# Four graph attention layers: the subtraction for the low part of layer 2's values moves from GpSimd to VectorE, with a new order of work on all engines

## The edit

`val_lo2` is made by VectorE and no longer by GpSimd. ScalarE makes layer 0's norm ahead of the four exponentials of layer 3. In VectorE's list the subtraction stands behind the dot products and behind the reciprocals of layers 2 and 1, directly ahead of `att_lo2`; the semaphore `val2_lo_done` goes away, as the later `att2_lo_done` covers it. The lists of all engines are put in another order, turn boundaries lie elsewhere (graph indices shift by one for part of the work, `OLDEST` goes from 7 to 6), the PSUM banks are shared among other tiles, and loads and preparations of weights at the start stand in other places. What is computed for a graph stays the same, operation by operation.

```diff
-OLDEST = 7
+OLDEST = 6
...
-        ps_prod3b = ps_v0b = ps_v2a = bank("bank0")
-        ps_y1 = ps_z2 = ps_att2 = ps_rows3 = ps_z3 = ps_v1b = ps_vfc = bank("bank1")
...
+        ps_mask = ps_mix3b = bank("bank0")
+        ps_y1 = ps_prod3a = ps_v1a = ps_v2a = bank("bank1")
...
@@ def _(pool): @@
-                if g2:
-                    pool.wait_ge(val2_hi_done, g2.count())
-                    pool.tensor_tensor(val_lo2[:], h2[:], val_hi2[:].bitcast(F32), ALU.subtract).then_inc(val2_lo_done, 1)
...
@@ def _(dve): @@
+                if g1:
+                    dve.wait_ge(norm0_done, g1.count())
...
+                    dve.tensor_tensor_reduce(junk_a[:], h0[:], v_b[0][:, 0, :], 1.0, 0.0, ALU.mult, ALU.add, s0[:, g1.slot, 0:1]).then_inc(dots0a_done, 1)
+                if g2:
+                    dve.tensor_tensor_reduce(sc1[:], ps_z1[:, 0:P], m_nat[:, g2.ring, :], -1.0, 3.0e38, ALU.add, ALU.min, mn1[:, g2.slot, :]).then_inc(max1_done, 1)
+                if g3:
+                    dve.reciprocal(rc2[:, g3.slot, :], sm2[:, g3.slot, :]).then_inc(recip2_done, 1)
+                if g1:
+                    dve.tensor_tensor_reduce(junk_b[:], h0[:], v_b[0][:, 1, :], 1.0, 0.0, ALU.mult, ALU.add, s0[:, g1.slot, 1:2]).then_inc(dots0b_done, 1)
+                if g6:
+                    dve.scalar_tensor_tensor(out=x3[:, g6.ring, :], in0=ps_y4[:], scalar=rc4[:, g6.slot, :], in1=x3[:, g6.ring, :], op0=ALU.mult, op1=ALU.add).then_inc(out_sum_done, 1)
...
+                    dve.reciprocal(rc1[:, g2.slot, :], sm1[:, g2.slot, :]).then_inc(recip1_done, 1)
+                if g3:
+                    dve.wait_ge(val2_hi_done, g3.count())
+                    dve.tensor_tensor(val_lo2[:], h2[:], val_hi2[:].bitcast(F32), ALU.subtract)
                 if g3:
                     dve.wait_ge(att2_hi_done, g3.count())
                     dve.tensor_tensor(att_lo2[:], ps_att2[:, 0:P], att_hi2[:].bitcast(F32), ALU.subtract).then_inc(att2_lo_done, 1)
...
@@ def _(pe): @@
                 if g2:
                     pe.wait_ge(att2_lo_done, g2.count())
-                    pe.wait_ge(val2_lo_done, g2.count())
                     mix(ps_y2, att_hi2, att_lo2, val_hi2, val_lo2).then_inc(mix2_done, 1)
...
+                if g3:
+                    product(ps_prod3a, hT_hi3, hT_lo3, 3, w_hi[3], w_lo[3], 3, 0, C)
                 if g4:
                     product(ps_prod4, h4_hi_b, h4_lo_b, 1, w_hi[4], w_lo[4], 5, 0, C4)
                 if g4:
                     product(ps_prod4, h4_hi_b, h4_lo_b, 2, w_hi[4], w_lo[4], 6, 0, C4)
+                if g2:
+                    pe.wait_ge(attn2_done, g2.count())
+                    pe.transpose(ps_att2[:, 0:P], sc2[:], eye[:]).then_inc(att2_turn_done, 1)
                 if g0:
                     pe.wait_ge(dots0b_done, g0.count())
                     pe.transpose(ps_z0[:, 0:P], s0[:, g0.slot, 0:1].broadcast_to([P, P]), eye[:]).then_inc(z0_row_done, 1)
-                if g2:
-                    pe.wait_ge(attn2_done, g2.count())
-                    pe.transpose(ps_att2[:, 0:P], sc2[:], eye[:]).then_inc(att2_turn_done, 1)
...
@@ def _(act): @@
+                if g0:
+                    act.wait_ge(shift0_done, g0.count())
+                    act.activation(h0[:], x0[:, g0.slot, :], ACT.Relu, scale=rstd0[:, g0.slot, :], bias=nm0[:, g0.slot, :]).then_inc(norm0_done, 1)
```

More of the change, by code:

```diff
@@ L357, in _, with turn @@
         def _(sp):
-            def turn(g0, g1, g2, g3, g4, g5, g6, g7):
-                if g0 and g0.first:
-                    sp.dma_start(x2[:], a0.rearrange("n x -> x n").broadcast_to([P, 2 * F])).then_inc(a0_load_done, 16)
-                if g0 and g0.first:
-                    sp.dma_start(x3[:], in_chunks(w0)).then_inc(w0_load_done, 16)
+            def turn(g0, g1, g2, g3, g4, g5, g6):
                 if g0 and g0.first:
@@ L423, in turn @@
                 if g3 and g3.first:
[L424 to L441, removed]
+                    sp.dma_start(val3b[:], in_chunks(w4)[:, 5, :]).then_inc(w4_loaded, 16)
+                if g6:
+                    sp.wait_ge(out_sum_done, g6.count())
+                    sp.dma_start(g6.row(out), x3[:, g6.ring, :]).then_inc(out_store_done[g6.ring], 16)
                 if g0:
@@ new lines, in turn @@
+                if g2 and g2.first:
+                    sp.dma_start(bias4[:], in_all_partitions(b4, F)).then_inc(b4_load_done, 16)
+                if g0 and g0.first:
+                    sp.dma_start(x2[:], a0.rearrange("n x -> x n").broadcast_to([P, 2 * F])).then_inc(a0_load_done, 16)
+                if g0 and g0.first:
+                    sp.dma_start(att3[:].rearrange("p h n -> p (h n)"), in_chunks(w1)[:, 3, :]).then_inc(w1_loaded, 16)
+                if g2 and g2.first:
+                    sp.dma_start(val3a[:], in_chunks(w4)[:, 4, :]).then_inc(w4_loaded, 16)
@@ L460, in turn @@
+                if g3 and g3.first:
+                    sp.dma_start(a4_b[:, 0, :], in_all_partitions(as4.rearrange("h f -> (h f)"), F)).then_inc(rows4_loaded, 16)
+                if g0 and g0.first:
+                    with nc.allow_non_contiguous_dma(reason="64 floats, once"):
+                        ins = sp.dma_start(afc_f[:], afc.rearrange("x (k o) -> o (x k)", k=2))
+                    ins.then_inc(consts_loaded, 16)
                 if g1 and g1.first:
+                    sp.wait_ge(pool_setup_done, 4)
+                    sp.wait_ge(v1_dots_done, 8)
@@ L499, in score_rows, with turn @@
                 return mm
-            def turn(g0, g1, g2, g3, g4, g5, g6, g7):
+            def turn(g0, g1, g2, g3, g4, g5, g6):
+                if g0 and g0.first:
+                    pe.wait_ge(consts_loaded, 48)
+                    pe.wait_ge(v0_dots_done, 8)
+                    in_all_rows(ps_v0b, v_f[0], 1)
                 if g0 and g0.first:
@@ L509, in turn @@
                 if g0 and g0.first:
-                    pe.wait_ge(consts_loaded, 48)
-                    pe.wait_ge(v0_dots_done, 8)
-                    in_all_rows(ps_v0a, v_f[0], 0).then_inc(pe_setup_done, 1)
+                    pe.wait_ge(dve_setup_done, 1)
+                    in_all_rows(ps_v2a, v_f[2], 0).then_inc(pe_setup_done, 1)
                 if g0 and g0.first:
-                    in_all_rows(ps_v0b, v_f[0], 1).then_inc(pe_setup_done, 1)
-                if g0 and g0.first:
-                    pe.wait_ge(dve_setup_done, 1)
                     in_all_rows(ps_v2b, v_f[2], 1)
-                if g1 and g1.first:
-                    in_all_rows(ps_v2a, v_f[2], 0).then_inc(pe_setup_done, 1)
+                if g3:
+                    pe.wait_ge(d3_lo_done, g3.count())
+                    pe.wait_ge(s3_spread_done, g3.count())
+                    pe.matmul(ps_z3[:], stat[:], mov[:].rearrange("p h n -> p (h n)"), start=True, stop=True).then_inc(z3_sum_done, 1)
+                if g3:
+                    product(ps_prod3a, hT_hi3, hT_lo3, 2, w_hi[3], w_lo[3], 2, 0, C)
                 if g4:
@@ L543, in turn @@
                     product(ps_prod4, h4_hi_a, h4_lo_a, 3, w_hi[4], w_lo[4], 3, 0, C4)
+                if g4:
+                    pe.wait_ge(h4b_lo_done, g4.count())
+                    product(ps_prod4, h4_hi_b, h4_lo_b, 0, w_hi[4], w_lo[4], 4, 0, C4)
                 if g2:
@@ L547, in turn @@
                     pe.transpose(ps_z2[:, 0:P], s2[:, g2.slot, 0:1].broadcast_to([P, P]), eye[:]).then_inc(z2_row_done, 1)
-                if g4:
-                    pe.wait_ge(h4b_lo_done, g4.count())
-                    product(ps_prod4, h4_hi_b, h4_lo_b, 0, w_hi[4], w_lo[4], 4, 0, C4)
+                if g0 and g0.first:
+                    in_all_rows(ps_v0a, v_f[0], 0).then_inc(pe_setup_done, 1)
                 if g3:
                     product(ps_prod3b, hT_hi3, hT_lo3, 1, w_hi[3], w_lo[3], 1, 1, C)
-                if g3:
-                    product(ps_prod3b, hT_hi3, hT_lo3, 2, w_hi[3], w_lo[3], 2, 1, C)
+                if g0:
+                    pe.wait_ge(mask_le0_done, g0.count())
+                    pe.transpose(ps_mask[:, 0:P], m_le0[:], eye[:]).then_inc(mask_turn_done, 1)
                 if g1:
@@ L583, in turn @@
                 if g3:
-                    product(ps_prod3a, hT_hi3, hT_lo3, 3, w_hi[3], w_lo[3], 3, 0, C).then_inc(prod3a_3_done, 1)
+                    product(ps_prod3b, hT_hi3, hT_lo3, 2, w_hi[3], w_lo[3], 2, 1, C)
                 if g1:
@@ L619, in turn @@
                     mm.then_inc(att3_turn_done, 1)
-                if g4:
-                    pe.wait_ge(dots4b_done, g4.count())
-                    if g4.has_next(3):
-                        pe.wait_ge(mixT1_lo_done, g4.count(back=-3))
-                    pe.transpose(ps_z4[:, 0:P], s4[:, g4.slot, 0:1].broadcast_to([P, P]), eye[:]).then_inc(z4_row_done, 1)
+                if g0 and g0.first:
+                    in_all_rows(ps_v1a, v_f[1], 0).then_inc(pe_setup_done, 1)
                 if g1:
@@ L635, in turn @@
```

(224 more changed lines are left out.)

577 lines of the change are left out of this document (190 added, 387 removed).

## The program it belongs to

```python
def attend(h, W, a, adj, axis):          # layers 0 and 1; layer 3 has 4 heads, then 1 head
    Wh = h @ W
    e = leaky(s_i(Wh @ a1) + s_j(Wh @ a2))
    return softmax(where(adj, e, -big), axis) @ Wh

h = maximum(layernorm(x), 0); x = x + leaky(attend(h, W0, a0))
h = maximum(layernorm(x), 0); x = x + elu(attend(h, W1, a1))
h = maximum(layernorm(x), 0)             # layer 2: scores from h @ W_fc.T, values are h itself
f1, f2 = (h @ W_fc.T) @ a_1, (h @ W_fc.T) @ a_2
x = x + elu(softmax(where(adj, leaky(f1[:, :, None] + f2[:, None, :]), -big)) @ h)
h = maximum(layernorm(x), 0)             # layer 3: two GAT layers, 512 -> 4 x 256 -> 512
x = x + gat(elu(gat(h, W1, 4 heads)), W2, 1 head)
```

## Baseline

| what | value |
| --- | --- |
| median of 3 runs | 3303.39 us (3303.27 to 3304.97) |
| the profiled execution | 3304.32 us, span 3302.5 us |
| TensorE matmul busy | 3194.0 us, 97% |
| VectorE busy | 2768.2 us, 84% |
| ScalarE busy | 2512.0 us, 76% |
| GpSimd busy | 1662.8 us, 50% |
| chain that ended last | PE 80%, DVE 8%, ACT 6%, issue 4%, POOL 1% |

### Profiler output for the unedited kernel

One profiled execution on the slowest core, in us unless ns is written; L12 is line 12 of the kernel. 1 busy time (PEld: TensorE's weight loads), 2 busy tenths in 40 slices (PEclk: granted clock), 3 DMA queues, 4 the chain that ended last, 5 costly groups with the idle time before them and its releaser, 6 DMA issues.

```text
span 3302.5 us, 55578 instructions
## 1 busy us (share of the span) xinstructions
PE 3194.0 (97%) x17312; PEld 2624.6 (79%) x17312; DVE 2768.2 (84%) x8429; ACT 2512.0 (76%) x6552; POOL 1662.8 (50%) x2967
## 2 busy tenths in 40 slices
PE   3899999999999999999999999999999999999997
PEld 2688888888888888888888888888888888888886
DVE  6788888888888888888888888888888888888885
ACT  3677777777777777777777777777777777777774
POOL 5455455455545545545545545554554554554552
PEclk7999999999999999999999999999999999999998
DMA  3000000000000000000000000000000000000000
GB/s 126 26 23 26 23 27 26 23 26 26 23 26 23 26 26 23 26 26 23 26 23 26 26 23 26 25 23 27 23 26 27 23 26 27 22 26 23 26 19 17
DMA packets 60070, 88.90 MB, mean 27 GB/s; under 512 B 6624, under 2 KB 23136, under 8 KB 59776
## 3 DMA queue, kind: packets, MB, share of 16 engines
q1 hardware_dynamic: 59776, 85.35, 8.1%
HBM read 51.77 MB, written 33.55 MB: 26 GB/s over the span
## 4 chain that ended last, share of the span: by engine, by line
PE 80%; DVE 8%; ACT 6%; issue 4%; POOL 1%; DMA 0%; DVEq 0%; SPq 0%; ACTq 0%
PE ps_bank L476 17%; PE ps_bank L478 17%; PE ps_bank L477 17%; PE ps_bank L680 4%; PE ps_bank L601 4%; PE ps_bank L669 3%; PE ps_bank L612 3%; DVE sb_junk_b L1376 3%; ACT sb_h L790 3%; DVE sb_junk_a L1372 3%; PE ps_bank L497 2%; PE ps_bank L491 2%; PE ps_bank L490 2%; PE ps_bank L492 2%; PE ps_bank L660 2%
## 5 line engine op out<-in xcount | busy, mean ns | idle before, releaser
L1076 POOL TENSOR_TENSOR sb_val_lo<-sb_h,sb_val_hi 128x512 fp32r<-128x512 f32 x128 | 164.6, 1286 | 540.9 <-ACT sb_val_hi L793 540.9
L476 PE MATMUL ps_bank<-sb_w_hi,sb_hT_hi 128*128 128x512 f32 x1024 | 421.5, 412 | 0.0
L476 PE MATMUL ps_bank<-sb_w_hi,sb_mix_hi 128*128 128x512 f32 x1024 | 417.1, 407 | 2.0 <-DVE sb_mix_lo L1211 1.5
L478 PE MATMUL ps_bank<-sb_w_hi,sb_mix_lo 128*128 128x512 f32 x1024 | 406.4, 397 | 0.0
L477 PE MATMUL ps_bank<-sb_w_lo,sb_mix_hi 128*128 128x512 f32 x1024 | 404.9, 395 | 0.0
L478 PE MATMUL ps_bank<-sb_w_hi,sb_hT_lo 128*128 128x512 f32 x1024 | 404.9, 395 | 0.0
L477 PE MATMUL ps_bank<-sb_w_lo,sb_hT_hi 128*128 128x512 f32 x1024 | 403.4, 394 | 0.0
L1092 POOL TENSOR_TENSOR sb_h<-sb_x,sb_h 128x512 f32<-128x512 f32 x128 | 164.5, 1285 | 281.0 <-ACT sb_h L853 281.0
L1088 POOL TENSOR_TENSOR sb_sc<-sb_sc,sb_rc 128x512 f32<-128x512 f32 x128 | 133.4, 1042 | 331.1 <-DVE sb_rc L1172 331.1
L897 ACT ACTIVATE sb_h<-ps_bank 128x512 f32<-128x512 f32 x128 | 76.5, 598 | 248.0 <-PE ps_bank L478 248.0
L476 PE MATMUL ps_bank<-sb_w_hi,sb_h_hi_b 128*128 128x512 f32 x512 | 234.8, 459 | 0.0
(11 more groups left out here) (246 smaller groups left out, 10698.9 us busy)
## 6 DMA issues: line engine op xcount, KB each, us to landing
sb_x<-in_x SPq DMA_DIRECT2D x128, 256.0 KB, 2.6
out<-sb_x SPq DMA_DIRECT2D x128, 256.0 KB, 2.0
sb_adj_i<-in_adj SPq DMA_DIRECT2D x128, 64.0 KB, 2.0
sb_x<-in_w SPq DMA_DIRECT2D x3, 1024.0 KB, 5.7
sb_sc<-in_w SPq DMA_DIRECT2D x3, 256.0 KB, 6.2
sb_att<-in_w SPq DMA_DIRECT2D x3, 256.0 KB, 6.7
sb_val3a<-in_w SPq DMA_DIRECT2D x3, 256.0 KB, 5.9
sb_val3b<-in_w SPq DMA_DIRECT2D x3, 256.0 KB, 6.1
```

What stands on the lines that cost most here:

```text
L476: pe.matmul(dst[:], a, wh[:, k, q * F:(q + 1) * F], start=(k == 0), stop=False)
L478: return pe.matmul(dst[:], b, wh[:, k, q * F:(q + 1) * F], start=False, stop=(k == n - 1))
L1076: pool.tensor_tensor(val_lo2[:], h2[:], val_hi2[:].bitcast(F32), ALU.subtract).then_inc(val2_lo_done, 1)
```

## Timing with the edit

Run time went down by 2.3%.

| | before | after |
| --- | --- | --- |
| median of 4 runs | 3303.78 us (3303.27 to 3304.97) | 3227.97 us (3227.11 to 3229.30) |
| ratio, 95% interval | | 0.977 (0.9753 to 0.9787) |
| span of the profiled execution | 3302.5 us | 3227.5 us |
| TensorE on the chain that ended last | 80% | 97% |
| VectorE busy | 2768.2 us | 2715.6 us |

The change takes 75.8 us off, 2.3%. The two profiled spans differ by 75.0 us: the first output comes 4.0 us earlier, and between the first and the last output 70.9 us are saved. So nearly all of it is gained turn by turn.

The account below looks back on a forecast made before the run. TensorE was taken to set the pace, standing still about 0.55 us per turn. From 3303 us, 68 us of waits went off and 6 us of new waits came on: 3241 us, range 3222 to 3274.

Parts of the forecast that it names:

- TensorE sets the pace and stands still at one place per turn: Ahead of the transposes of layer 0's scores and layer 2's weights, TensorE was said to wait 0.15 and 0.51 us.
- the overlap stretches the dot: VectorE's last dot beside GpSimd's val_lo2: 1.67 us instead of 0.69, the extra 0.98 us read as mutual hindrance.
- the loss per turn: TensorE's waits at the two transposes: about 0.55 us per turn, times 124, so up to 68 us to gain.
- its estimate of 0.1 us for a transpose: Time of one small transpose on TensorE, estimated within the 0.51 us before layer 2's weights.
- New small waits of 0.05 us per turn: Behind the added subtraction, on the way to layer 2's mix and layer 0's weights: some 6 us in all.
- The start: The rebuilt start of the kernel, which happens once, was put at no difference.
- The strongest way to the other side: VectorE's 0.69 us subtraction delays TensorE in full each turn, giving 3320 us; slower had chance 0.07.
- the shorter dot and the earlier reciprocal: On VectorE, the dot falls to about 0.69 us and layer 2's reciprocal goes ahead of it.

## Afterwards

### Why the prediction was right, and what it missed

The main cause: GpSimd's subtraction ran beside VectorE's last dot product and held it up for 1 us in each turn (1661 ns on average instead of 691 for the same operation of layer 1; 673 ns after the change). TensorE waited for that dot and for the reciprocal queued behind it. When GpSimd was made to wait until the dot was done, with nothing else changed, the time fell from 3302.70 to 3225.97 us, as much as the whole change gave (3303.78 to 3227.97 us).

- That TensorE sets the pace and stands still at one place per turn, ahead of two small transposes, was right. After the change TensorE is 97% of the chain that ended last instead of 80%, and the waits of its weight loads ahead of the two transposes fall from 128 and 126 times to two each.
- That the overlap stretches the dot, and not the dot's own work, was right. The dot took 700 ns with the subtraction moved to VectorE in the old order, and as much with the subtraction kept on GpSimd but started later. With only the reciprocal put ahead of it, the dot started 0.25 us later against GpSimd, took 0.25 us less and again ended 0.55 us after GpSimd's end, so one was blocked by the other. The Trainium skill, page "SBUF — State Buffer", section "SBUF: two separate sides", says that VectorE and GpSimd share a pair of SBUF ports, for which a VectorE instruction with two SBUF inputs and a GpSimd instruction that reads SBUF compete, and that the one that starts first keeps the pair for its whole instruction and blocks the other. These traces agree: the dot has both inputs in SBUF; the output sum, with one in PSUM, took 0.74 us beside GpSimd and 0.75 without it; and where the dot started first, in the new order with the subtraction still on GpSimd, it kept its 0.67 us and GpSimd lost time instead. The one that starts second loses the time of the overlap but for 0.14 us, whichever it is: the dot 0.98 of 1.12 us before the change and 0.73 of 0.87 with the reciprocal ahead of it, GpSimd 0.04 of 0.18 us and in one turn 0.35 of 0.49. No run moved an input of the dot to PSUM, so that the place of the inputs decides is read from a comparison of different operations.
- The term of the sum that was mis-sized is the loss per turn. The prediction put it at 0.55 us and so the gain at 68 us; its estimate of 0.1 us for a transpose held (0.11). From the last matmul ahead of the two transposes to the next product it was 0.99 us before and 0.38 us after: 0.61 us. The move alone in the old order, and the wait on GpSimd alone, both shortened the period of a turn from 24.920 to 24.30 us, 0.62 us, and took 77 us off. The missing 0.06 us lie behind the second transpose: the product starts 0.09 us after it in a TensorE that has been standing still, and 0.03 us when it has not.
- New small waits of 0.05 us per turn were forecast behind the added subtraction, at layer 2's mix and at layer 0's weights. The size was met, the place was not, so the 6 us in the sum were luck: neither shows a wait in each turn after the change, and the move alone in the old order costs nothing. The new order brings the loss. A weight load of one of layer 3's products waits 0.2 us for VectorE in 126 turns, and the steps to its matmul and to the next one take 0.513 us together on average over 98 turns, where two steps usually take 0.465. The period is 24.343 us after the change and 24.349 with the new order and the subtraction still on GpSimd, but 24.297 with the move alone: 0.046 us, or some 6 us over the run. That this wait is the 0.046 us was read from the timeline and not tried by itself.
- The start was put at no difference. The first output came 4.0 us earlier after the change; it came 2.6 us earlier with the move alone. So of the 13 us between 3241 and 3227.97, some 9 are the loss per turn and 4 the start.
- The strongest way to the other side, that the subtraction delays TensorE by its full 0.69 us in each turn, did not show: VectorE was given 0.67 us and lost 1 us of blocked time, and its busy time fell from 2768.2 to 2715.6 us.
- The prediction counted the shorter dot and the earlier reciprocal as one gain, without a price for either. Putting the reciprocal ahead of the dot, alone, took 46.4 us off, as the wait for it was the longer one; but it does not add to the shorter dot, which removes that wait as well. Nor does the new order add to the move: the new order with the subtraction still on GpSimd took 71.0 us off and the move alone 77.1 us; the two together took 75.8 us, which by the intervals of the ratios cannot be told from the move alone.

### What to carry to other kernels

When one instruction takes far longer than its sisters of the same form (1661 ns against 691), look at what another engine runs beside it before moving work: one more wait on GpSimd, which put 1.3 us of work 1 us later, was worth as much as a move and a new order. The mean duration of a group of instructions was enough to find this case, and the timeline of all engines showed the partner. Two remedies for the same wait need not add up, so each should be timed alone; here the new order, beside the move, lengthened the turn by 0.046 us by a wait elsewhere.

### What was not expected of the hardware

That the blocking depends on which of the two starts first, to this degree: with the subtraction 0.17 us ahead the dot took 1.67 us, 0.42 us ahead 1.42 us, and 0.49 us behind the dot's start the dot took 0.67 us while GpSimd lost 0.04 us. With the subtraction only 0.18 us behind the dot's start GpSimd lost 0.35 us, and the dot still nothing.

And that a TensorE that stood still loses a little more than the wait: in each turn before the change the first product started 0.09 us after the transpose that had waited, and not 0.03. With the reciprocal ahead of the dot, where the first transpose waited and the second did not, it was the second that came late, by 0.15 us and not 0.11, and the product behind it started at 0.03 us again.
